# First layer: 32-row sums split over two column groups and ordered anew; attention layer: own scores as one row and a PE-made column

## Chip, cores and metric

The kernel runs on one core of one Trainium2 chip. The metric is the device time of one execution in microseconds, from the core's first to its last instruction and what lies around them. Before the change it is 7423.41 us, the median of three runs (7399.59 to 7478.59).

## What is computed

A graph network of two layers on 6250 nodes and 206250 edges, sorted by destination. The first layer makes a message for each edge and takes four statistics of it per destination node; the second is a convolution followed by an attention layer with two heads. Cut to what the change touches:

```python
z2 = concatenate([node_feat[src], node_feat[dst], edge_feat], -1)
e  = relu(z2 @ W_pre + b_pre)                 # per edge, 128 wide
deg = segment_sum(1, dst);  s = segment_sum(e, dst);  q = segment_sum(e * e, dst)
mx = segment_max(e, dst);   mn = segment_min(e, dst)
...
h = (x @ W).reshape(N, heads, C)              # attention layer
e = leaky(a_src[src] + a_dst[dst], 0.2)
m = segment_max(e, dst);  ex = exp(e - m[dst])
alpha = ex / segment_sum(ex, dst)[dst];  out = segment_sum(h[src] * alpha, dst)
```

## The kernel before

Edges are handled in chunks of 512 (four blocks of 128). A chunk's destinations lie in a window of 32 nodes (W = 32) that starts at the chunk's base. Each phase is written as one instruction stream per engine, all with the same helper `pipeline(engine, T, U, D, stages)`: a hardware loop whose body holds U unrolled iterations, and in each of these the listed stages run in the order of the list. A stage with lag L works in iteration i on chunk i - L. Engines meet through semaphores only; `j.slot(n)` is the buffer (chunk number modulo n), and `q` below is `j.slot(2)`. The order in a list is the order on that engine's queue, so whatever stands behind a waiting stage waits too.

**First layer (`phase_l0`, 404 chunks, U = 4).** POOL (`gather`, L597) fetches the source rows of a chunk with four indirect DMAs into `G`, which has four slots; gather of chunk j waits until `d2` of chunk j - 4 is done. SP loads edge features, the window's rows of `Btab`, indices and metadata in pairs of chunks; ACT issues the load of the scan masks (`masks`, L687).

- DVE, in this order: `base` (register load of the window base), `d2` (L618, adds Z and G into EE, lag 2), `d1` (L612, lag 0), `hot` (L626, the one-hot tiles `oh`, lag 3), `d3` (two scans L637 and L639 for the running maximum and minimum, lag 4), `d4a` and `d4b` (L653, add a 32-column window of results from PSUM tile TT into `acc`, lags 5 and 7).
- PE, in this order: `p4` (L793, lag 6), `p3a` and `p3b` (L780, transposes of the scan results into BK, lag 5), `p1` (L732, edge features times weights into Z, two banks, lag 1), `t1` (L750 transposes SN into TT, and L765 counts degrees, lag 5), `t2`, `p2` (L740 transposes EE for the scans, L744 sums by one-hot, lag 3).
- `p2` sums EE (value and square) over the chunk's four blocks into 32 rows of the PSUM tile SS, rows 2q * 32 on, 256 columns, one matmul after another into the same rows. `p4` does the same for the maximum and minimum out of BS into rows (2q + 1) * 32 on of the same tile. Each matmul in float32 shows as two records.
- ACT: `e1` (L708) and `e2` (L715) copy SS to SN, `a1` (L670, L672) applies relu and square, `a2a` and `a2b` (L692) copy BK to BS, `half` (L677) casts `oh`. Order: e1, a1, masks, e2, a2a, a2b, half.
- `t1` waits for e1, e2, `d4a` of the chunk before and `d4b`. `p1` of chunk j waits for `d2` of chunk j - 2.

**Attention layer (`phase_gat`, 408 chunks, U = 8).** POOL gathers into `Gt` (L1803, eight slots, gather of chunk j waits for `t5` of chunk j - 8). SP loads, in pairs, the metadata and, with L1787, the window's own scores `ad`, a column of 128 partitions with one float each. PE order: `t5` (L1978, L1979, L1982), `t4` (L1969), `t1` (L1951, transposes the masked scores M into MT, lag 1), `t3` (L1961, a matmul with one moving column), `t2` (L1957). `t5`, `t4` and `t1` each begin with two matmuls on zeros (L1942). DVE `highest` (L1847) reduces MT and raises the semaphore that `score` (L1852, adds `ad`) and ACT's `a1` (L1909, MT plus `ad` as bias) wait for.

Of the kernel before, what the change touches and what calls it, by code (L numbers as in the profile page):

```python
# [9 lines left out]
ALU = mybir.AluOpType  # L10
# [7 lines left out]
CH = 512  # L18
# [461 lines left out]
def phase_l0(nc, d, v):  # L480
# [10 lines left out]
    with ExitStack() as ph:  # L491
# [10 lines left out]
        ST = sbt(ph, "ST", [128, 2, 2, CH])  # L502
        BS = sbt(ph, "BS", [128, 2, 2, CH])
        SN = sbt(ph, "SN", [128, 2, 2, 128])
        Z = [pst(ph, f"Z{k}", [128, CH]) for k in range(2)]
        ET = [pst(ph, f"ET{k}", [128, CH]) for k in range(2)]
        SS = pst(ph, "SS", [128, 512])
        BK = [pst(ph, f"BK{k}", [128, CH]) for k in range(2)]
        TT = pst(ph, "TT", [128, 512])
        S1v = [TT[:, q * 64:q * 64 + 384].rearrange("p (a n) -> p a n", a=3)[:, :, 0:W] for q in range(2)]  # L510
        S2v = [TT[:, 160 + q * 64:416 + q * 64].rearrange("p (a n) -> p a n", a=2)[:, :, 0:W] for q in range(2)]
        l_we = sem("l_we")
        l_ms = [sem(f"l_ms{k}") for k in range(2)]
        l_md = [sem(f"l_md{k}") for k in range(2)]
# [87 lines left out]
        @blk.vector  # L602
        def _(e):
            e.memset(ST[:, :, :, :], 0.0).then_inc(s_i, 1)
            e.memset(SN[:, :, :, :], 0.0).then_inc(s_i, 1)
            e.wait_ge(s_i, 2)
            T = load_T(e, tb, 0)

            def d1(j):
                k = j.slot(4)  # L610
                wait_pair(e, l_db, j, 16)
                e.tensor_scalar(ZR[64:KW, k, :], dstb[64:KW, k, :], baseF[64:KW, ds(j.at(), 1)], nid[64:KW, 0:1],  # L612
                                ALU.subtract, ALU.is_equal).then_inc(s_zr, 1)

            def d2(j):
                wait(e, s_p1, j.at(1))
                wait(e, l_g[j.slot(4)], 64 * j.uses(4))
                e.tensor_tensor(EE[:, j.slot(4), 1, :], Z[j.slot(2)][:, :],  # L618
                                G[:, j.slot(4), :, :].rearrange("p s f -> p (s f)"), ALU.add).then_inc(s_d2, 1)
# [24 lines left out]
            def base(j):  # L644
                keep(e, regs, j, base_of(e, tb, j))

            def d4(j, S, n, lo, turn, s_out):
                b = kept(e, regs, j)
                wait(e, s_t1, turn)
                if not j.first(1):  # L650
                    wait(e, s_out, j.at())
                a = acc[:, lo:lo + n, ds(b, W)]
                e.tensor_tensor(a, a, S, ALU.add).then_inc(s_out, 1)  # L653

            def d4a(j):
                d4(j, S1v[j.slot(2)], 3, 0, j.at(1), s_d4a)

            def d4b(j):
                d4(j, S2v[j.slot(2)], 2, 3, j.at(3), s_d4b)

            pipeline(e, T, U, D, [(4, base), (2, d2), (0, d1), (3, hot), (4, d3), (5, d4a), (7, d4b)])

        @blk.scalar
        def _(e):
# [35 lines left out]
            def e1(j):  # L700
                wait(e, s_p2, j.at(1))
                if j.first(1):
                    e.wait_ge(s_i, 2)
                if not j.first(2):
                    wait(e, s_t1, j.at(-1))
                q = j.slot(2)
                p = slice(2 * q * W, (2 * q + 1) * W)
                e.copy(SN[p, q, :, :], SS[p, 0:256].rearrange("p (a n) -> p a n", a=2)).then_inc(s_e1, 1)  # L708

            def e2(j):  # L710
                wait(e, s_p4, j.at(1))
                wait(e, s_t1, j.at(1))
                q = j.slot(2)
                p = slice((2 * q + 1) * W, (2 * q + 2) * W)
                e.copy(SN[p, q, :, :], SS[p, 0:256].rearrange("p (a n) -> p a n", a=2)).then_inc(s_e2, 1)  # L715

            pipeline(e, T, U, D, [(5, e1), (2, a1), (2, masks), (6, e2), (5, a2a), (5, a2b), (3, half)])

        @blk.tensor
        def _(e):  # L720
            e.wait_ge(l_we, 64)
            e.wait_ge(s_i, 2)
            T = load_T(e, tb, 0)

            def p1(j):
                q, k = j.slot(2), j.slot(4)
                wait(e, s_zr, j.at(1))
                wait_pair(e, l_in, j, 48)
                if not j.first(2):
                    wait(e, s_d2, j.at(-1))  # L730
                for s in range(4):
                    mm = e.matmul(Z[q][:, s * 128:(s + 1) * 128], ZR[0:KW, k, s * 128:(s + 1) * 128], WB[0:KW, k, :],  # L732
                                  start=True, stop=True)
                mm.then_inc(s_p1, 1)

            def p2(j):
# [4 lines left out]
                mm.then_inc(s_p2t, 1)  # L741
                wait(e, s_oh, j.at(1))
                for s in range(4):
                    mm = e.matmul(SS[2 * q * W:(2 * q + 1) * W, 0:256], oh[:, k, s, :], EE[:, k, :, s * 128:(s + 1) * 128],  # L744
                                  start=(s == 0), stop=(s == 3))
                mm.then_inc(s_p2, 1)

            def halves(j):
                for a in range(2):
                    t = e.transpose(TT[:, (1 + a) * 128:(2 + a) * 128], SN[:, j.slot(2), a, :], ident[:, :])  # L750
                return t

            def turn(j):
# [7 lines left out]
            def t1(j):  # L761
                turn(j)
                wait(e, s_a1, j.at(1))
                for s in range(4):
                    mm = e.matmul(TT[:, 64 * j.slot(2):64 * j.slot(2) + W], onesb[:, :], ohb[:, j.slot(4), s, :], start=(s == 0), stop=(s == 3))  # L765
                mm.then_inc(s_t1, 1)

            def t2(j):
# [20 lines left out]
            def p4(j):  # L789
                q, k = j.slot(2), j.slot(4)  # L790
                wait(e, s_a2[1], j.at(1))
                for s in range(4):
                    mm = e.matmul(SS[(2 * q + 1) * W:(2 * q + 2) * W, 0:256], oh[:, k, 4 + s, :], BS[:, q, :, s * 128:(s + 1) * 128],  # L793
                                  start=(s == 0), stop=(s == 3))
                mm.then_inc(s_p4, 1)

            pipeline(e, T, U, D, [(6, p4), (5, p3a), (5, p3b), (1, p1), (5, t1), (7, t2), (3, p2)])
# [910 lines left out]
def phase_gat(nc, d, v):  # L1708
# [6 lines left out]
    with ExitStack() as ph:  # L1715
        meta = sbt(ph, "metat", [128, 8, 12], I32)
        G = sbt(ph, "Gt", [128, 8, 4, 130])
        ad = sbt(ph, "ad", [128, 8, 1])
        iob = sbt(ph, "iobt", [128, 2, W])
        neq = sbt(ph, "neqt", [128, 2, 4, W])  # L1720
        M = sbt(ph, "M", [128, 2, 4, W, 2])
        i2 = sbt(ph, "i2", [128, 2 * W])
        lr = sbt(ph, "lrt", [1, 2, 2 * W])
        TE = sbt(ph, "TE", [128, 2, 256])
# [48 lines left out]
        def _(e):  # L1773
            T = load_T(e, tb, 1)

            def load(j):
# [3 lines left out]
                c = pair_of(e, tb, j)  # L1780
                bases = base_of(e, tb, j), base_of(e, tb, Entry(j.i, j.o + 1))
                if not j.first(8):
                    wait_sync(e, s_a1, j.at(-6), s_sync)
                    wait_sync(e, s_lt0, j.at(-6), s_sync)
                e.dma_start(meta[:, k:k + 2, :], d["meta"][ds(c, 2), :, :].rearrange("a p s -> p a s")).then_inc(l_mt[k // 2], 16)
                for h in range(2):
                    e.dma_start(ad[:, k + h, :], ADT[ds(bases[h], W), :].rearrange("(a n) h -> a (n h)", a=1).to_broadcast([2, 2 * W])).then_inc(l_mt[k // 2], 16)  # L1787

            pipeline(e, T, U, D, [(0, load)])

# [18 lines left out]
        def _(e):  # L1809
# [34 lines left out]
            def highest(j):  # L1844
                q = j.slot(2)
                wait(e, s_t1, j.at(1))
                e.tensor_reduce(lt[:, q, 0:1], MT[q][:, 0:256], mybir.AxisListType.X, ALU.max).then_inc(s_mx, 1)  # L1847

            def score(j):
                k, q = j.slot(8), j.slot(2)  # L1850
                wait(e, s_mx, j.at(1))
                e.tensor_tensor(lt[:, q, 1:2], lt[:, q, 0:1], ad[:, k, :], ALU.add).then_inc(s_lt0, 1)  # L1852

            def leak_score(j):
                q = j.slot(2)
# [45 lines left out]
        def _(e):  # L1901
            T = load_T(e, tb, 1)

            def a1(j):
                k, q = j.slot(8), j.slot(2)
                wait(e, s_mx, j.at(1))
                if not j.first(2):
                    wait(e, s_ex, j.at(-1))
                e.activation(TE[:, q, :], MT[q][:, 0:256], ACT.Identity, bias=ad[:, k, 0:1]).then_inc(s_a1, 1)  # L1909

            def a2(j):
                wait(e, s_df, j.at(1))
# [23 lines left out]
        def _(e):  # L1936
# [5 lines left out]
                    e.matmul(bank[:, :], zw[:, :], zm[:, :], start=True, stop=True)  # L1942

            def t1(j):
                q = j.slot(2)
                wait(e, s_m, j.at(1))
                if not j.first(2):
                    wait(e, s_a1, j.at(-1))
# [1 line left out]
                for s in range(2):  # L1950
                    m = e.transpose(MT[q][:, s * 128:(s + 1) * 128],  # L1951
                                    M[:, q, 2 * s:2 * s + 2, :, :].rearrange("p s n h -> p (s n h)"), ident[:, :])
                m.then_inc(s_t1, 1)

            def t2(j):
# [309 lines left out]
```

## Time and profile before

| | before |
|---|---|
| median of 3 runs | 7423.41 us (7399.59 to 7478.59) |
| profiled execution | 7439.93 us |
| span of the profiled execution | 7438.1 us, 138193 instructions |
| PE, PEld, DVE, ACT, POOL busy | 80%, 54%, 58%, 35%, 51% of the span |
| mean granted PE clock | 0.825 of full speed |
| first layer, first to last scan (L637) | 159.7 to 3264.2 us, 404 chunks |
| attention layer, first to last leak (L1880) | 4683.8 to 7301.3 us, 408 chunks |
| DMA | 504.34 MB in 531416 packets, 328647 of them under 512 B |

How to read it: PE is matmul and PEld is weight load, which overlap; DVE, ACT, POOL and SP are the vector, scalar, gpsimd and sync engines. Busy time counts no register, branch or semaphore instructions. Starts of PE records are as taken and their ends are modelled. "idle before <- X" is what released an engine after idle time: "issue" is nothing that the profile shows, "remote" a semaphore event that does not match the end of a record.

### The profile page before, as it was taken

The numbers are of one execution on the slowest core, as the hardware profiler recorded it, in microseconds if no ns is written. First come the engines' busy times: TensorE is split into PE (matmuls) and PEld (weight loads), VectorE is DVE, ScalarE is ACT, GpSimd is POOL, SyncE is SP. The second block draws the span as 40 slices with busy tenths as digits, with TensorE's granted clock in tenths as the row PEclk, the third lists the DMA queues.
The fourth block names the chain that finished last, engine by engine and source line by source line (L and its number), as shares of the span: only waits on it lengthen the run. The fifth ranks groups of instructions, "written<-read, shape, count | busy, mean of one in ns | idle before, by whom it ended". The sixth has DMA issues, their size and how long they took to land. (4 is left out here: it accounts for less than half of the span.)

```text
span 7438.1 us, 138193 instructions
## 1 busy us (share of the span) xinstructions
PE 5932.0 (80%) x33074; PEld 3979.9 (54%) x33278; DVE 4305.5 (58%) x13323; ACT 2602.5 (35%) x6777; POOL 3768.2 (51%) x3867
## 2 busy tenths in 40 slices
PE   3888888888888888876778776588788788788884
PEld 3555555555555555543566664355555555555553
DVE  4555556555555555556666665455555555555557
ACT  1444444444434444431322224233333323333335
POOL 3555555554445555521455552566656656556652
PEclk7898989998888889998888887677777767767776
DMA  5333333333333333333111111222222222222222
GB/s 143 96 96 96 96 97 99 100 97 95 95 91 96 96 96 96 96 87 90 34 39 38 39 39 27 41 43 43 43 42 44 43 41 43 41 42 43 43 42 46
DMA packets 531416, 504.34 MB, mean 68 GB/s; under 512 B 328647, under 2 KB 390672, under 8 KB 531023
## 3 DMA queue, kind: packets, MB, share of 16 engines
q0 software_dynamic: 122832, 255.14, 15.1%
q1 hardware_dynamic: 337654, 130.31, 8.0%
q10 hardware_dynamic: 70794, 117.58, 4.8%
q14 instruction: 112, 0.92, 0.0%
q8 instruction: 24, 0.39, 0.0%
HBM read 476.98 MB, written 25.63 MB: 68 GB/s over the span
## 5 line engine op out<-in xcount | busy, mean ns | idle before, releaser
L597 POOL DMA_INDIRECT G<-Atab,ms x1616 | 1581.1, 978 | 1561.9 <-DVE EE L618 920.7
L1803 POOL DMA_INDIRECT Gt<-TAB,metat x1632 | 1570.4, 962 | 1168.0 <-issue 449.7
L793 PE MATMUL SS<-BS,oh 128*32 128x256 f32 x3232 | 899.5, 428 | 123.9 <-ACT BS L692 98.7
L744 PE MATMUL SS<-EE,oh 128*32 128x256 f32 x3232 | 921.4, 431 | 93.7 <-issue 54.7
L1287 POOL DMA_INDIRECT Gc<-XS,metac x560 | 538.6, 962 | 496.9 <-issue 197.7
L653 DVE TENSOR_TENSOR acc<-acc,TT 128x64 f32 (+1 forms) x808 | 178.1, 233 | 1026.1 <-remote 787.1
L744 PEld LDWEIGHTS SS<-EE,oh 128*32 128x32 f32 x3232 | 354.7, 120 | 506.1 <-issue 272.8
L793 PEld LDWEIGHTS SS<-BS,oh 128*32 128x32 f32 x3232 | 359.1, 121 | 442.0 <-ACT BS L692 141.2
L1982 PE MATMUL SR<-P,Gt 128*128 128x64 f32 x3264 | 565.9, 326 | 21.7 <-issue 20.8
L670 ACT ACTIVATE EE<-EE 128x512 f32<-128x512 f32 x404 | 254.5, 630 | 868.4 <-DVE EE L618 712.3
L1888 DVE TENSOR_TENSOR acc<-acc,SR 128x64 f32 (+1 forms) x816 | 178.3, 218 | 636.7 <-remote 433.0
L1982 PEld LDWEIGHTS SR<-P,Gt 128*128 128x128 f32 x3264 | 499.1, 232 | 55.0 <-issue 22.5
L1432 ACT COPY acc<-CP 128x300 f32<-128x300 f32 x690 | 285.1, 428 | 668.3 <-PE CP L1470 523.2
L637 DVE TENSOR_TENSOR_SCAN ST<-mm,ST,ET 128x512 f32<-128x512 bf16 x404 | 514.9, 1274 | 1.2 <-issue 0.7
L692 ACT COPY BS<-BK 128x512 f32<-128x512 f32 x808 | 439.2, 588 | 202.6 <-remote 169.6
L639 DVE TENSOR_TENSOR_SCAN ST<-mm,ST,ET 128x512 f32<-128x512 bf16 x404 | 507.1, 1255 | 0.0
L732 PE MATMUL Z<-WB,ZR 96*128 96x128 f32 x3232 | 436.5, 278 | 70.0 <-issue 70.0
L1942 PE MATMUL PT<-zm,zw 128*128 128x512 bf16 x614 | 270.8, 502 | 270.5 <-ACT EX L1925 234.9
L1470 PE MATMUL CP<-O 128*128 128x300 bf16 x1380 | 335.3, 331 | 189.3 <-ACT acc L1432 84.0
L1445 PE MATMUL OT<-acc 128*128 128x180 f32 x2300 | 482.9, 337 | 0.5 <-ACT acc L1432 0.5
L780 PE MATMUL BK<-ident,ST 128*128 128x128 f32 x3232 | 456.7, 284 | 13.6 <-issue 13.6
L780 PEld LDWEIGHTS BK<-ident,ST 128*128 128x128 f32 x3232 | 356.1, 144 | 200.3 <-issue 199.5
(292 smaller groups left out, 10785.7 us busy)
## 6 DMA issues: line engine op xcount, KB each, us to landing
mm<-MM ACTq DMA_DIRECT2D x202, 512.0 KB
ZR<-in_eft SPq DMA_DIRECT2D x202, 256.0 KB
Gt<-TAB,metat POOLq DMA_INDIRECT x1632
tb<-DF SPq DMA_DIRECT2D x202, 128.0 KB
G<-Atab,ms POOLq DMA_INDIRECT x1616
dq<-DQ SPq DMA_DIRECT2D x12, 768.0 KB, 5.9
Gc<-XS,metac POOLq DMA_INDIRECT x560
ad<-ADT SPq DMA_DIRECT2D x408, 0.5 KB
```

The source lines that it names most:

```text
L597: e.indirect_dma_start(G[:, k, s, :], None, Atab, bass.IndirectOffsetOnAxis(ap=ms[:, k, s:s + 1], axis=0)).then_inc(l_g[k], 16)
L637: e.tensor_tensor_scan(ST[:, q, 0, :], mm2[:, k // 2, 0, ds(k % 2 * CH, CH)], ET[q][:, :], ST[:, 1 - q, 0, CH - 1:CH], ALU.mult, ALU.max)
L639: e.tensor_tensor_scan(ST[:, q, 1, :], mm2[:, k // 2, 1, ds(k % 2 * CH, CH)], ET[q][:, :], ST[:, 1 - q, 1, CH - 1:CH], ALU.max, ALU.min).t ...
L692: e.copy(BS[:, q, a, :], BK[a][:, :]).then_inc(s_a2[a], 1)
L732: mm = e.matmul(Z[q][:, s * 128:(s + 1) * 128], ZR[0:KW, k, s * 128:(s + 1) * 128], WB[0:KW, k, :], start=True, stop=True)
L744: mm = e.matmul(SS[2 * q * W:(2 * q + 1) * W, 0:256], oh[:, k, s, :], EE[:, k, :, s * 128:(s + 1) * 128], start=(s == 0), stop=(s == 3))
L780: mm = e.transpose(BK[a][:, s * 128:(s + 1) * 128], ST[:, q, a, s * 128:(s + 1) * 128], ident[:, :])
L793: mm = e.matmul(SS[(2 * q + 1) * W:(2 * q + 2) * W, 0:256], oh[:, k, 4 + s, :], BS[:, q, :, s * 128:(s + 1) * 128], start=(s == 0), stop=( ...
L1287: e.indirect_dma_start(G[:, k, s, :], None, XS, bass.IndirectOffsetOnAxis(ap=meta[:, k, s:s + 1], axis=0)).then_inc(l_g[k], 16)
L1445: mm = e.matmul(OT[k][:, 0:DB], acc[:, 0, h * 128:(h + 1) * 128], C[k][:, h, :], start=(h == 0), stop=(h == NB - 1))
L1803: e.indirect_dma_start(G[:, k, s, :], None, TAB, bass.IndirectOffsetOnAxis(ap=meta[:, k, s:s + 1], axis=0)).then_inc(l_g[k], 16)
L1982: m = e.matmul(SR[q][:, 0:2 * W], G[:, k, s, 0:128], P[:, q, s * 2 * W:(s + 1) * 2 * W], start=(s == 0), stop=(s == 3))
```

## The change

In the first layer:

- `p2` and `p4` send even blocks to one group of 32 rows and odd blocks to the next, so each leaves two partial sums. `p4` gets a PSUM tile of its own, SX; its bank comes from Z, which now has one bank instead of two, so `p1` of chunk j waits for `d2` of chunk j - 1.
- The transposes of SN become matmuls with I2, a 128 x 64 tile that holds the identity folded in two, which adds the two partial sums while it transposes. e1 and e2 copy 64 rows instead of 32.
- DVE's list starts with `d4a` and `d4b`, with lags 6 and 8 instead of 5 and 7. ACT's order becomes e1, a1, masks, half, a2a, a2b, e2.

In the attention layer the own scores are loaded as one row of one partition, twice over; `t1` adds a matmul of that row with a single 1, which makes the column in MT[:, 256]; DVE copies it to `adc` behind `highest`; `score` and `a1` use `adc`. SP waits for `t1` instead of `a1` and `score`.

```diff
-        Z = [pst(ph, f"Z{k}", [128, CH]) for k in range(2)]
+        I2 = sbt(ph, "I2", [128, 2, W])
+        Z = pst(ph, "Z", [128, CH])
+        SX = pst(ph, "SX", [128, 512])
...
-            pipeline(e, T, U, D, [(4, base), (2, d2), (0, d1), (3, hot), (4, d3), (5, d4a), (7, d4b)])
+            pipeline(e, T, U, D, [(6, d4a), (8, d4b), (4, base), (2, d2), (0, d1), (3, hot), (4, d3)])
...
-            pipeline(e, T, U, D, [(5, e1), (2, a1), (2, masks), (6, e2), (5, a2a), (5, a2b), (3, half)])
+            pipeline(e, T, U, D, [(5, e1), (2, a1), (2, masks), (3, half), (5, a2a), (5, a2b), (6, e2)])
...
-                if not j.first(2):
-                    wait(e, s_d2, j.at(-1))
+                if not j.first(1):
+                    wait(e, s_d2, j.at())
...
-                    mm = e.matmul(SS[2 * q * W:(2 * q + 1) * W, 0:256], oh[:, k, s, :], EE[:, k, :, s * 128:(s + 1) * 128],
-                                  start=(s == 0), stop=(s == 3))
+                    r = 2 * q + s % 2
+                    mm = e.matmul(SS[r * W:(r + 1) * W, 0:256], oh[:, k, s, :], EE[:, k, :, s * 128:(s + 1) * 128],
+                                  start=(s < 2), stop=(s >= 2))
...
-                    t = e.transpose(TT[:, (1 + a) * 128:(2 + a) * 128], SN[:, j.slot(2), a, :], ident[:, :])
+                    t = e.matmul(TT[:, (1 + a) * 2 * W:(2 + a) * 2 * W], SN[:, j.slot(2), a, :],
+                                 I2[:, :, :].rearrange("p a n -> p (a n)"), start=True, stop=True)
...
-                    mm = e.matmul(SS[(2 * q + 1) * W:(2 * q + 2) * W, 0:256], oh[:, k, 4 + s, :], BS[:, q, :, s * 128:(s + 1) * 128],
-                                  start=(s == 0), stop=(s == 3))
+                    r = 2 * (1 - q) + s % 2
+                    mm = e.matmul(SX[r * W:(r + 1) * W, 0:256], oh[:, k, 4 + s, :], BS[:, q, :, s * 128:(s + 1) * 128],
+                                  start=(s < 2), stop=(s >= 2))
...
-        ad = sbt(ph, "ad", [128, 8, 1])
+        ad = sbt(ph, "ad", [1, 8, 2, 2 * W])
+        adc = sbt(ph, "adc", [128, 2, 1])
...
-                    e.dma_start(ad[:, k + h, :], ADT[ds(bases[h], W), :].rearrange("(a n) h -> a (n h)", a=1).to_broadcast([2, 2 * W])).then_inc(l_mt[k // 2], 16)
+                    e.dma_start(ad[:, k + h, :, :], ADT[ds(bases[h], W), :].rearrange("(a n) h -> a (n h)", a=1).unsqueeze(1).to_broadcast([1, 2, 2 * W])).then_inc(l_mt[k // 2], 16)
...
+                e.tensor_copy(adc[:, q, :], MT[q][:, 256:257]).then_inc(s_mx, 1)
...
-                e.activation(TE[:, q, :], MT[q][:, 0:256], ACT.Identity, bias=ad[:, k, 0:1]).then_inc(s_a1, 1)
+                e.activation(TE[:, q, :], MT[q][:, 0:256], ACT.Identity, bias=adc[:, q, 0:1]).then_inc(s_a1, 1)
...
+                m = e.matmul(MT[q][:, 256:257], ad[:, k, :, :].rearrange("a t n -> a (t n)"), ones[0:1, 0:1],
+                             start=True, stop=True)
```

## Rows read from the trace of the kernel before

**Rows 1.** Stretches: length; PE, PEld, DVE, ACT, POOL busy; granted clock; DMA share, GB/s.

```profile
1200.00:1600.00 400.00, 341.76 (x2207) 218.49 (x2206) 234.13 (x366) 168.57 (x368) 206.43 (x211) 0.93 0.37 97
...
5600.00:6000.00 400.00, 321.54 (x1535) 212.42 (x1567) 223.52 (x946) 123.65 (x440) 242.64 (x252) 0.78 0.21 43
6000.00:6400.00 400.00, 331.88 (x1485) 220.91 (x1512) 215.78 (x911) 120.71 (x422) 234.49 (x245) 0.70 0.21 42
```

**Rows 2.** Groups by shape, 1000 to 2400 us: busy, mean ns | idle before, releasers.

```profile
L744 PE MATMUL SS<-EE,oh 128*32 128x256 f32 x1452 | 416.2, 433 | 34.5 <-issue 22.5 <-DVE oh L626 11.2
L793 PE MATMUL SS<-BS,oh 128*32 128x256 f32 x1455 | 408.7, 431 | 53.6 <-ACT BS L692 42.3 <-issue 11.2
...
L692 ACT COPY BS<-BK 128x512 f32<-128x512 f32 x362 | 196.6, 588 | 88.5 <-remote 74.5 <-PE BK L780 8.6 <-issue 1.8
...
L750 PE MATMUL TT<-ident,SN 128*128 128x128 f32 x362 | 71.6, 274 | 8.4 <-issue 8.4
```

**Rows 3.** Waits, 1000 to 2400 us (181 chunks): total us, times, longest.

```profile
POOL G L597 <- DVE EE L618: 402.5, 99, 5.4
DVE acc L653 <- remote: 356.3, 85, 6.9
...
DVE acc L653 <- PE TT L765: 95.6, 38, 4.6
```

**Rows 4.** Timeline of PE at 1500 us: start, us, engine, line, what.

```profile
1500.57 1.27 PE L744 MATMUL SS<-EE,oh 128*32 128x256 f32 x5
...
1501.68 0.38 PE L744 MATMUL SS<-EE,oh 128*32 128x256 f32 x1
...
1501.71 0.38 PE L793 MATMUL SS<-BS,oh 128*32 128x256 f32 x1
```

**Rows 5.** Timeline, all engines, from 1525 us: how work resumes.

```profile
1525.31 0.51 DVE L653 TENSOR_TENSOR acc<-acc,TT 128x96 f32 x2 [3.20 <-remote]
1526.16 1.06 PE L732 MATMUL Z<-WB,ZR 96*128 96x128 f32 x8
1526.51 0.69 DVE L618 TENSOR_TENSOR EE<-Z,G 128x512 f32<-128x512 f32 x1 [0.70 <-issue]
...
1527.99 1.12 POOL L597 DMA_INDIRECT G<-Atab,ms  x1 [3.67 <-DVE EE L618]
1528.21 1.27 DVE L637 TENSOR_TENSOR_SCAN ST<-mm,ST,ET 128x512 f32<-128x512 bf16 x1
1528.35 1.91 PE L744 MATMUL SS<-EE,oh 128*32 128x256 f32 x8 [0.33 <-DVE oh L626]
```

**Rows 6.** Timeline, all engines, 1534 to 1541 us: a wait told "remote".

```profile
1534.63 0.25 PE L765 MATMUL TT<-ohb,onesb 128*128 128x32 bf16 x4
...
1538.51 0.95 POOL L597 DMA_INDIRECT G<-Atab,ms  x1 [0.30 <-issue]
...
1541.14 0.51 DVE L653 TENSOR_TENSOR acc<-acc,TT 128x96 f32 x2 [6.08 <-remote]
```

**Rows 7.** Groups by shape, attention, 5000 to 7000 us, as in rows 2.

```profile
L1961 PE MATMUL NL<-neg,ln 1*128 1x1 f32 x622 | 146.7, 302 | 137.7 <-DVE ln L1868 99.5 <-issue 38.1
...
L1922 ACT COPY nl<-NL 128x1 f32<-128x1 f32 x312 | 49.1, 157 | 86.2 <-remote 57.3 <-PE NL L1961 20.9 <-issue 8.0
```

**Rows 8.** Waits, attention, 5000 to 7000 us (311 chunks), as in rows 3.

```profile
ACT P L1931 <- remote: 349.8, 141, 6.0
...
POOL Gt L1803 <- remote: 236.8, 86, 3.3
POOL Gt L1803 <- PE SR L1982: 225.1, 99, 3.4
```

**Rows 9.** DMA, 5000 to 7000 us: a queue's packets, MB, share; then issues.

```profile
q1 hardware_dynamic: 82862, 2.09, 2.4%
...
ad<-ADT SPq DMA_DIRECT2D x311, 0.5 KB
```

More of the change, by code:

```diff
@@ L504, in phase_l0 @@
         SN = sbt(ph, "SN", [128, 2, 2, 128])
-        Z = [pst(ph, f"Z{k}", [128, CH]) for k in range(2)]
+        I2 = sbt(ph, "I2", [128, 2, W])
+        Z = pst(ph, "Z", [128, CH])
         ET = [pst(ph, f"ET{k}", [128, CH]) for k in range(2)]
         SS = pst(ph, "SS", [128, 512])
+        SX = pst(ph, "SX", [128, 512])
         BK = [pst(ph, f"BK{k}", [128, CH]) for k in range(2)]
         TT = pst(ph, "TT", [128, 512])
-        S1v = [TT[:, q * 64:q * 64 + 384].rearrange("p (a n) -> p a n", a=3)[:, :, 0:W] for q in range(2)]
-        S2v = [TT[:, 160 + q * 64:416 + q * 64].rearrange("p (a n) -> p a n", a=2)[:, :, 0:W] for q in range(2)]
+        S1v = [TT[:, q * W:q * W + 6 * W].rearrange("p (a n) -> p a n", a=3)[:, :, 0:W] for q in range(2)]
+        S2v = [TT[:, (3 - q) * W:(7 - q) * W].rearrange("p (a n) -> p a n", a=2)[:, :, 0:W] for q in range(2)]
         l_we = sem("l_we")
@@ L605, in _ @@
             e.memset(SN[:, :, :, :], 0.0).then_inc(s_i, 1)
-            e.wait_ge(s_i, 2)
+            halves = ident[:, :].rearrange("p (a h n) -> p a h n", a=2, h=2)
+            e.tensor_tensor(I2[:, :, :], halves[:, :, 0, :], halves[:, :, 1, :], ALU.add).then_inc(s_i, 1)
+            e.wait_ge(s_i, 3)
             T = load_T(e, tb, 0)
@@ L617, in d2 @@
                 wait(e, l_g[j.slot(4)], 64 * j.uses(4))
-                e.tensor_tensor(EE[:, j.slot(4), 1, :], Z[j.slot(2)][:, :],
+                e.tensor_tensor(EE[:, j.slot(4), 1, :], Z[:, :],
                                 G[:, j.slot(4), :, :].rearrange("p s f -> p (s f)"), ALU.add).then_inc(s_d2, 1)
@@ L702, in e1 @@
                 if j.first(1):
-                    e.wait_ge(s_i, 2)
+                    e.wait_ge(s_i, 3)
                 if not j.first(2):
@@ L706, in e1 @@
                 q = j.slot(2)
-                p = slice(2 * q * W, (2 * q + 1) * W)
+                p = slice(2 * q * W, (2 * q + 2) * W)
                 e.copy(SN[p, q, :, :], SS[p, 0:256].rearrange("p (a n) -> p a n", a=2)).then_inc(s_e1, 1)
@@ L713, in e2 @@
                 q = j.slot(2)
-                p = slice((2 * q + 1) * W, (2 * q + 2) * W)
-                e.copy(SN[p, q, :, :], SS[p, 0:256].rearrange("p (a n) -> p a n", a=2)).then_inc(s_e2, 1)
-            pipeline(e, T, U, D, [(5, e1), (2, a1), (2, masks), (6, e2), (5, a2a), (5, a2b), (3, half)])
+                p = slice(2 * (1 - q) * W, 2 * (2 - q) * W)
+                e.copy(SN[p, q, :, :], SX[p, 0:256].rearrange("p (a n) -> p a n", a=2)).then_inc(s_e2, 1)
+            pipeline(e, T, U, D, [(5, e1), (2, a1), (2, masks), (3, half), (5, a2a), (5, a2b), (6, e2)])
         @blk.tensor
@@ L721, in _ @@
             e.wait_ge(l_we, 64)
-            e.wait_ge(s_i, 2)
+            e.wait_ge(s_i, 3)
             T = load_T(e, tb, 0)
@@ L728, in p1 @@
                 wait_pair(e, l_in, j, 48)
-                if not j.first(2):
-                    wait(e, s_d2, j.at(-1))
+                if not j.first(1):
+                    wait(e, s_d2, j.at())
                 for s in range(4):
-                    mm = e.matmul(Z[q][:, s * 128:(s + 1) * 128], ZR[0:KW, k, s * 128:(s + 1) * 128], WB[0:KW, k, :],
+                    mm = e.matmul(Z[:, s * 128:(s + 1) * 128], ZR[0:KW, k, s * 128:(s + 1) * 128], WB[0:KW, k, :],
                                   start=True, stop=True)
@@ L764, in t1 @@
                 for s in range(4):
-                    mm = e.matmul(TT[:, 64 * j.slot(2):64 * j.slot(2) + W], onesb[:, :], ohb[:, j.slot(4), s, :], start=(s == 0), stop=(s == 3))
+                    mm = e.matmul(TT[:, W * j.slot(2):W * j.slot(2) + W], onesb[:, :], ohb[:, j.slot(4), s, :], start=(s == 0), stop=(s == 3))
                 mm.then_inc(s_t1, 1)
@@ L1782, in load @@
                 if not j.first(8):
-                    wait_sync(e, s_a1, j.at(-6), s_sync)
-                    wait_sync(e, s_lt0, j.at(-6), s_sync)
+                    wait_sync(e, s_t1, j.at(-6), s_sync)
                 e.dma_start(meta[:, k:k + 2, :], d["meta"][ds(c, 2), :, :].rearrange("a p s -> p a s")).then_inc(l_mt[k // 2], 16)
                 for h in range(2):
-                    e.dma_start(ad[:, k + h, :], ADT[ds(bases[h], W), :].rearrange("(a n) h -> a (n h)", a=1).to_broadcast([2, 2 * W])).then_inc(l_mt[k // 2], 16)
+                    e.dma_start(ad[:, k + h, :, :], ADT[ds(bases[h], W), :].rearrange("(a n) h -> a (n h)", a=1).unsqueeze(1).to_broadcast([1, 2, 2 * W])).then_inc(l_mt[k // 2], 16)
             pipeline(e, T, U, D, [(0, load)])
@@ L1846, in highest @@
                 wait(e, s_t1, j.at(1))
-                e.tensor_reduce(lt[:, q, 0:1], MT[q][:, 0:256], mybir.AxisListType.X, ALU.max).then_inc(s_mx, 1)
+                e.tensor_reduce(lt[:, q, 0:1], MT[q][:, 0:256], mybir.AxisListType.X, ALU.max)
+                e.tensor_copy(adc[:, q, :], MT[q][:, 256:257]).then_inc(s_mx, 1)
             def score(j):
@@ L1851, in score @@
                 wait(e, s_mx, j.at(1))
-                e.tensor_tensor(lt[:, q, 1:2], lt[:, q, 0:1], ad[:, k, :], ALU.add).then_inc(s_lt0, 1)
+                e.tensor_tensor(lt[:, q, 1:2], lt[:, q, 0:1], adc[:, q, :], ALU.add).then_inc(s_lt0, 1)
             def leak_score(j):
@@ L1944, in t1 @@
             def t1(j):
-                q = j.slot(2)
+                k, q = j.slot(8), j.slot(2)
                 wait(e, s_m, j.at(1))
@@ L1952, in t1 @@
                                     M[:, q, 2 * s:2 * s + 2, :, :].rearrange("p s n h -> p (s n h)"), ident[:, :])
+                if j.o % 2 == 0:
+                    wait(e, l_mt[k // 2], 48 * j.uses(8))
+                m = e.matmul(MT[q][:, 256:257], ad[:, k, :, :].rearrange("a t n -> a (t n)"), ones[0:1, 0:1],
+                             start=True, stop=True)
                 m.then_inc(s_t1, 1)
```

## The prediction

> **What bounds the kernel now.** I read the busy time by stretch first, then the groups, the waits, and the timeline of single chunks. By stretches no engine is full [rows 1]: in the first layer PE is busy 342 of 400 us, DVE 234, POOL 206; in attention PE 322 to 332, POOL 235 to 243. The first layer takes about 3104 us for 404 chunks, 7.7 us each, and attention 2618 us for 408, 6.4 us each; the rest is untouched.
>
> The timeline says what the shares do not. A gather of a chunk is four calls of 0.95 us with 0.30 us between them, 5.0 us, so POOL alone would need 404 x 5.0 = 2020 us for the first layer. The missing 1080 us are stops: POOL waits for DVE's d2, in 1000 to 2400 us 99 times for 402.5 us, about 4 us each [rows 3]. Around a stop [rows 5]: d4a and d4b at 1525.31, then 0.70 us in which DVE loads the base register, then d2 from 1526.51 to 1527.20, and POOL starts at 1527.99. What holds d4a is t1, and here two kinds of wait must be kept apart. 38 waits of 2.5 us end with t1's own record, 95.6 us in all; 85 waits of 4.2 us, 356.3 us, end "remote" [rows 3]. One of these: t1's record ends at 1534.88, POOL gathers until 1539.46, and DVE moves at 1541.14 [rows 6]. So PE's signals arrive late while gathers are in flight, and arrive together about 1.7 us behind the last call. Attention shows it too: ACT waits 349.8 us "remote" for transposes, and POOL stands 236.8 + 225.1 us for PE's t5 in 311 chunks, 1.49 us a chunk [rows 8]; 5.0 + 1.49 is the 6.4 us pace. So both phases are a ring: gathers, a late signal from PE, DVE (or directly POOL), gathers. PE's length counts only where its record, and not the late signal, comes last.
>
> **The change, first layer.** *p2 and p4.* A whole p2 alone takes 1.91 us for its eight records [rows 5], 0.21 us from start to start. Two 32-row sums into different row groups already run side by side where p2 meets p4: L744 starts at 1501.68 and L793 at 1501.71, while each keeps its own 0.21 us step [rows 4]. With even and odd blocks in two groups I expect four steps instead of eight: 1.91 - 4 x 0.21 = 1.05 us. That is -0.86 us each for p2 and p4, -1.7 us a chunk where they stand apart, and about -0.9 us where they overlap today. The mean record of 0.43 us [rows 2] is latency and not pitch; I expect it to stay or grow a little.
>
> The Trainium skill (TensorEngine Tiling (Array Packing), Theoretical Speedup) promises up to four times for a result dimension of 32. By it the two sums together could fall to a quarter when all four groups run at once, some 0.9 us a chunk for both. Two at once are seen [rows 4], four in no row, and my sum keeps to two.
>
> *halves.* Two transposes (274 ns mean, [rows 2]) become two float32 matmuls of 64 columns, each two records with a full 128-column weight load. The nearest row is L732, eight such records in 1.06 us [rows 5], 0.13 us each. So 4 x 0.13 = 0.5 for about 0.25 us: +0.25 us. The copies e1 and e2 take 64 partitions x 256 columns now; L692 copies 128 x 512 in 588 ns [rows 2], so they cannot cost more than that, and they lie beside PE's next stages: nothing. Net on PE: -0.65 us (overlapping) to -1.5 us (apart), I take -1.1 us.
>
> *One Z bank.* p1(j) now stands behind d2(j - 1). Today p1 starts at 1526.16 and d2 ends at 1527.20 [rows 5], so p1, t1 and the transposes that the scan waits for come 1.1 us later, and the scan, at 1528.21, some 0.9 us. It is behind the start of the gathers, which hide it: the following d2 at about 1531.5 may slip by 1 us and still beats their end at 1533. If that cover fails, 0.9 us on each of some 220 stops in the phase (99 x 404 / 181) is +200 us.
>
> *Order on DVE.* The new list is the old one rotated: behind d3 still come d4a, d4b, base, d2. Only the branch back moves to where DVE waits anyway. What stands ahead of d2 is 0.70 us [rows 5]; if the branch, once in four chunks, costs as much and is hidden now, that is -70 us, and I take 0. On ACT half (a cast of 128 columns) changes places with e2 (a copy of 256): a2a comes no later. No new DMA, and the I2 setup is one operation.
>
> *What reaches the end.* The 38 waits that end with t1's record shrink by 1.1 us: 42 us per 181 chunks, x 404 / 181 = -93 us. Of the 85 late ones some will vanish because PE posts before the gathers close the way; one in six of 85 x 4.2 us is 60 us, x 2.23 = -134 us. That share is a choice: below it lies 0, above it half (-400 us). Against this I charge half of the Z price, +100 us. Sum: -127 us, I take -130. Bounds: -600 us (PE's whole 1.5 us a chunk) and +200 us.
>
> **The change, attention.** *PE.* The one-column matmul is like L1961: two records of 302 ns, 0.58 us at half clock and about 0.3 at full [rows 7]. How much of PE reaches the pace I read from two stretches: from granted clock 0.78 to 0.70 PE slows by 11%, and calls fall from 252 to 245, 2.8% [rows 1]. A quarter, then: 0.45 x 0.25 x 408 = +46 us. Bounds 0 and 0.58 x 408 = +237 us. *DVE.* A copy of one column, nearest ACT's 157 ns [rows 7], sits ahead of score and a1; by the same quarter +16 us, bounds 0 and +64. *SP.* It now waits for a PE signal that can be late by up to 6 us, but loads six chunks ahead; nothing. The load itself goes from 128 packets of 4 bytes to 2 of 256 bytes. In 2000 us that is 311 x 128 = 39808 of q1's 82862 packets [rows 9], which fall in the midst of the gathers. They take 2.4% of the DMA engines at most, so as work they are nothing. If they help to hold up PE's signals, some of the 1.49 us a chunk (608 us in the phase) comes back; no row separates them from gathers, so 0 to half, -300 us; nearer to 0, a tenth: -60 us. Attention comes out at 0.
>
> The Trainium skill (DMA: Bandwidth & Descriptors, the table at its head) wants transfers of 512 B or more and calls smaller ones read-modify-write. By it 256 B rows would still be small, so the gain would only be that of their number.
>
> Sum: 7438 - 130 = 7308 us for a profiled span, 7310 for its time of 7440. The median of the runs shown is 17 us below the profiled time, so I forecast 7293 us.
>
> **Rivals.** (A) *Much faster*: with PE shorter a second and third chunk get signalled ahead of the closing, and the fewer packets open attention. Half of the late waits of the first layer (-400) with a third of attention's stops (-200), less the costs of 100 us: 7423 - 500 = 6920 us, and up to 7180 us with less of both. For: L793 and L744 already interleave; against: release instants follow the end of POOL's calls, not PE. (B) *Nothing*: PE's saved time turns into waiting for the same late signals, 7380 to 7430 us. For: 85 of the 123 waits for t1 are late ones. This includes that odd and even blocks in one stream don't overlap. (C) *Slower*: the single Z bank. If the d2 after next then misses the end of the gathers, each stop grows by 0.9 us, +200, against -93: 7530 us. It decides if p1 is released more than 1 us later than today at most stops; for it speaks that d2 itself needs p1 and the gather, against it the 1.5 us of cover. (D) *Attention's PE work on the path*: +237 + 64 - 130 gives 7590 us; the two stretches speak against it [rows 1].
>
> **Chances.** My forecast (7180 to 7370) 0.45, A 0.15, B 0.25, C 0.11, D 0.04. I give 7293 us, range 7080 to 7460: it takes in B and the near part of A, and leaves out A's far part, C and D. What a measurement here can tell from no change is 1%, 74 us, below 7349 or above 7497. Faster: A, and 0.40 of the forecast, 0.55. Slower: most of C and D, 0.13. Within: 0.32.
>
> **What would show it.** p2 and p4 with eight records in about 1.05 us, starts in pairs 0.03 us apart. L653's waits on L765 shrinking, "remote" ones still there. POOL stops for d2 near 4 us but fewer than 99 in 181 chunks. L732 behind L618 at every resumption. In attention a new PE record like L1961, q1 packets nearly halved, the pace near 6.4 us. It is wrong if the L744 steps stay single, if POOL's stops grow past 4.5 us (then C), or if attention's pace moves by more than 0.2 us (the packets or PE).

## Result and profile after

The changed kernel takes 7474.18 us against 7429.82 us, 35 runs of each: a ratio of 1.0056 (95% interval 1.0042 to 1.0070). That lies within the 1% that the prediction counts as no change, though the interval is above 1; it is a small loss where a gain of 130 us was forecast, and 14 us outside the range. A second comparison (e9, below) gave 1.0046 (1.0024 to 1.0068). The profiled execution took 7530 us and has a span of 7528.5 us, 90 us above that of before. It lies above all 35 timed runs (at most 7518 us), and the medians are only 44 us apart, so the lengths of phases below overstate the loss.

By phases, from the first to the last scan and from the first to the last leak: the first layer went from 3104 to 3084 us, attention from 2618 to 2710 us, and what lies between them from 1420 to 1430 us. Stretches of the changed kernel, columns as in rows 1 (the last column pair is DMA share and GB/s):

```profile
1200.00:1600.00 400.00, 289.79 (x2263) 213.41 (x2261) 233.13 (x363) 167.16 (x359) 200.00 (x205) 0.80 0.36 95
5600.00:6000.00 400.00, 329.43 (x1592) 227.65 (x1622) 214.19 (x953) 120.75 (x416) 227.86 (x239) 0.73 0.19 41
6000.00:6400.00 400.00, 329.76 (x1581) 227.60 (x1610) 217.82 (x967) 120.84 (x421) 229.65 (x242) 0.74 0.19 41
```

In the first layer PE is busy 290 of 400 us instead of 342, and POOL makes 205 calls instead of 211: PE's relief is real and the pace is not better. The granted clock fell too, from 0.93 to 0.80 in this stretch and from 0.90 to 0.80 over the whole first layer, and records that the change left alone got longer: the transposes into BK from 284 to 317 ns and the products into Z from 278 to 298 ns on average over the execution. So part of PE's time that the split saved went into slower records. In attention there are 239 and 242 calls for 252 and 245 [rows 1].

PE at one place of the first layer, where p2 and p4 meet (start, us, line, what):

```profile
1504.36 0.41 PE L749 MATMUL SS<-EE,oh 128*32 128x256 f32 x2
1504.38 0.41 PE L800 MATMUL SX<-BS,oh 128*32 128x256 f32 x2
1504.60 0.39 PE L749 MATMUL SS<-EE,oh 128*32 128x256 f32 x2
1504.62 0.39 PE L800 MATMUL SX<-BS,oh 128*32 128x256 f32 x2
...
1505.06 0.39 PE L800 MATMUL SX<-BS,oh 128*32 128x256 f32 x2
```

Sixteen records, both sums whole, start within 0.7 us, and the last ends after 1.09 us. All four groups of 32 rows run at once, each with its own step of 0.21 us; before, the two sums met only by pairs [rows 4]. The Trainium skill (TensorEngine Tiling (Array Packing), Theoretical Speedup) gives up to four times for a result dimension of 32. The trace agrees: one sum alone took 1.91 us before [rows 5], two would take 3.82 us, and both together now take 1.09 us, 3.5 times less. This is at a granted clock of 1.00; at 0.50 the step is 0.43 us (at 1511.66 and 1512.09 us in the same trace).

Waits of the first layer, 1000 to 2400 us (181 chunks as before):

```profile
POOL G L599 <- DMA ms<-in_meta: 251.1, 42, 7.0
DVE acc L657 <- PE TT L771: 249.1, 87, 6.5
POOL G L599 <- DVE EE L622: 238.2, 66, 5.1
...
DVE acc L657 <- remote: 170.2, 50, 6.2
```

Before, in the same stretch, the line for the indices was this:

```profile
POOL G L597 <- DMA ms<-in_meta: 83.4, 16, 6.4
```

POOL's stops for d2 fell from 402.5 to 238.2 us [rows 3], and its stops for the indices of the gathers rose from 83.4 to 251.1 us. The sum is 489 us against 486 us. POOL is the pacemaker, and what it stands still has not changed.

Attention, the new instructions and POOL's waits (5000 to 7000 us, 301 chunks instead of 311), two views of the changed kernel:

```profile
L1963 PE MATMUL MT<-ones,ad 1*128 1x1 f32 x604 | 141.3, 301 | 0.0
```

```profile
POOL Gt L1810 <- remote: 288.0, 106, 3.3
POOL Gt L1810 <- PE SR L1994: 244.5, 103, 3.9
```

The matmul's mean record is 301 ns, as in the nearest row. Its two records together take 0.38 us at full clock (132 ns from start to start, then 245 ns) and 0.58 us at half clock (235, then 347 or 348 ns). The stops for t5 went from 185, 461.9 us, in 311 chunks [rows 8] to 209, 532.5 us, in 301. Each is as long as before, 2.5 us; there are more of them.

### The profile page after: what moved, and what is told of

It reads as the page before. It is cut to its first block and busy times, and to the rows that moved or that the text cites. A ratio compares the mean times of both kernels' runs of the same rounds, so it can differ in the third digit from the quotient of the medians.

```text
span 7528.5 us, 141859 instructions
## 1 busy us (share of the span) xinstructions
PE 5662.9 (75%) x34702; PEld 4093.3 (54%) x34906; DVE 4355.5 (58%) x13732; ACT 2635.8 (35%) x6777; POOL 3741.0 (50%) x3867
## 5 line engine op out<-in xcount | busy, mean ns | idle before, releaser
L1810 POOL DMA_INDIRECT Gt<-TAB,metat x1632 | 1554.8, 953 | 1266.9 <-issue 433.4
L736 PE MATMUL Z<-WB,ZR 96*128 96x128 f32 x3232 | 497.8, 298 | 275.7 <-DVE EE L622 139.8
L749 PE MATMUL SS<-EE,oh 128*32 128x256 f32 x3232 | 599.1, 491 | 35.4 <-issue 33.8
L800 PE MATMUL SX<-BS,oh 128*32 128x256 f32 x3232 | 583.7, 496 | 31.6 <-ACT BS L696 18.0
L736 PEld LDWEIGHTS Z<-WB,ZR 96*128 96x128 f32 x3232 | 446.3, 212 | 283.3 <-issue 253.5
L786 PEld LDWEIGHTS BK<-ident,ST 128*128 128x128 f32 x3232 | 424.2, 164 | 241.6 <-issue 237.4
L786 PE MATMUL BK<-ident,ST 128*128 128x128 f32 x3232 | 531.9, 317 | 5.4 <-issue 3.2
L755 PE MATMUL TT<-I,SN 128*128 128x64 f32 x1624 | 291.0, 275 | 305.7 <-issue 304.7
L1364 DVE TENSOR_SCALAR O<-iotaD,VA 128x128 bf16<-128x128 f16 x1380 | 340.3, 247 | 225.7 <-PE CP L1477 91.3
```

The costliest lines, as they stand in the source:

```text
L736: mm = e.matmul(Z[:, s * 128:(s + 1) * 128], ZR[0:KW, k, s * 128:(s + 1) * 128], WB[0:KW, k, :], start=True, stop=True)
L749: mm = e.matmul(SS[r * W:(r + 1) * W, 0:256], oh[:, k, s, :], EE[:, k, :, s * 128:(s + 1) * 128], start=(s < 2), stop=(s >= 2))
L786: mm = e.transpose(BK[a][:, s * 128:(s + 1) * 128], ST[:, q, a, s * 128:(s + 1) * 128], ident[:, :])
L800: mm = e.matmul(SX[r * W:(r + 1) * W, 0:256], oh[:, k, 4 + s, :], BS[:, q, :, s * 128:(s + 1) * 128], start=(s < 2), stop=(s >= 2))
L1810: e.indirect_dma_start(G[:, k, s, :], None, TAB, bass.IndirectOffsetOnAxis(ap=meta[:, k, s:s + 1], axis=0)).then_inc(l_g[k], 16)
```

## Experiments

All ratios are against before in the same comparison. Before itself came out at two levels: 7430 to 7448 us in the first comparison and in that of e6 to e9, 7271 to 7284 us in all others. They are called the 7440 level and the 7270 level here, and the parts weigh differently on them. The expectations speak of slow and quick chips; that it is the chip which differs is not shown, since the record gives the same chip number for e6 to e9 (7448 us) and for e14 to e17 (7271 us), and does not say whether that is one chip.

**The two layers apart.** e1 has the first layer of the change, e2 its attention layer.

> The first layer of the changed kernel, the attention layer of the old one. In the profiled pair the first layer went from 3104 to 3084 us and attention from 2618 to 2710 us. Theory G (the ring of gathers and late PE signals): PE's saved time comes back as waiting, so this is 0.997 of before, about 7405 us, range 7370 to 7430. Rival P (the second part hides a gain of the first, since attention lost 92 us in one execution and the median lost only 44): this alone would be 0.990 to 0.994, 7355 to 7385 us.

> The old first layer, the changed attention layer. Theory: the whole loss is here, 1.008 to 1.012 of before, 7490 to 7520 us, attention from first to last leak about 2690 us instead of 2618. Rival (the loss in attention is chance of one execution): 1.000 to 1.003.

Before took 7272 us here. e1: 0.9882 (0.9859 to 0.9905). e2: 1.0262 (1.0234 to 1.0290). The first layer takes 2960 us in e1, and about 3025 in e2 and e3, which leave it alone; attention takes 2746 us in e2 and 2540 in e1. So the change is a small gain and a loss, and both are larger than theory G thought. Runs again:

> The changed kernel once more, on one chip with the three parts of the first layer. If the two layers add up as the earlier runs say (0.9882 for the first layer alone, 1.0262 for attention alone), it is their product, 1.014, and more than the 1.0056 of the first comparison. Rival: they don't add up, and 1.006 stands.

> The changed attention layer alone, once more, because its 1.0262 and the 0.9882 of the first layer alone came from a chip on which the old kernel takes 7272 us, and the whole change reads 1.005 on chips where it takes 7430 to 7448 us. Theory V (the gathers' pace differs from chip to chip, and where they are slower more of PE's work is hidden): on a chip of 7430 or more 1.008 to 1.015, on one of 7270 again 1.026. Rival (chance): 1.02 to 1.03 anywhere.

> The changed first layer alone, once more. By theory V 0.992 to 0.996 on a slow chip and 0.988 on a quick one; the product with the attention layer alone should be 1.005 on a slow chip.

> The changed attention layer alone beside it on the same chip: 1.026 where before takes about 7270 us, 1.008 to 1.015 where it takes about 7440 us.

e9, beside a before of 7448 us: 1.0046. e12 and e13, beside one of 7281 us: 1.0264 (1.0232 to 1.0296) and 0.9921 (0.9892 to 0.9949). e19, beside 7284 us: 1.0254 (1.0227 to 1.0281). The parts are steady at the 7270 level; their product there is 1.014 to 1.018, more than the 1.005 at the 7440 level. The whole change was never run at the 7270 level, nor the changed attention alone at the 7440 level. But e9's attention phase is 2703 us, where the old attention in the same comparison takes 2635 us in e6, 2636 in e7 and 2659 in e8: +44 to +69 us, not +200. So the same attention part costs less at the 7440 level. Why is open: theory V's reason, slower gathers, does not show in the calls, whose usual length is 0.95 us at both levels.

**What costs in attention.** e3 adds only the matmul, e4 takes away only the small packets, e16 adds only the copy, e18 gives SP its old waits back:

```diff
 e3, end of t1
+                m = e.matmul(MT[q][:, 256:257], ones[0:1, :], ones[0:1, 0:1], start=True, stop=True)
                 m.then_inc(s_t1, 1)
 e4
-                    e.dma_start(ad[:, k + h, :], ADT[ds(bases[h], W), :].rearrange("(a n) h -> a (n h)", a=1).to_broadcast([2, 2 * W])).then_inc(l_mt[k // 2], 16)
+                    e.dma_start(ad[:, k + h, :, :], ADT[ds(bases[h], W), :].rearrange("(a n) h -> a (n h)", a=1).unsqueeze(1).to_broadcast([1, 2, 2 * W])).then_inc(l_mt[k // 2], 16)
...
+            e.memset(adc[:, :], 0.0).then_inc(s_i, 1)
...
-                e.tensor_tensor(lt[:, q, 1:2], lt[:, q, 0:1], ad[:, k, :], ALU.add).then_inc(s_lt0, 1)
+                e.tensor_tensor(lt[:, q, 1:2], lt[:, q, 0:1], adc[:, :], ALU.add).then_inc(s_lt0, 1)
...
-                e.activation(TE[:, q, :], MT[q][:, 0:256], ACT.Identity, bias=ad[:, k, 0:1]).then_inc(s_a1, 1)
+                e.activation(TE[:, q, :], MT[q][:, 0:256], ACT.Identity, bias=adc[:, 0:1]).then_inc(s_a1, 1)
...
 e16, highest
-                e.tensor_reduce(lt[:, q, 0:1], MT[q][:, 0:256], mybir.AxisListType.X, ALU.max).then_inc(s_mx, 1)
+                e.tensor_reduce(lt[:, q, 0:1], MT[q][:, 0:256], mybir.AxisListType.X, ALU.max)
+                e.tensor_copy(adc[:, q, :], MT[q][:, 255:256]).then_inc(s_mx, 1)
 e18, SP of e2
-                    wait_sync(e, s_t1, j.at(-6), s_sync)
+                    wait_sync(e, s_a1, j.at(-6), s_sync)
+                    wait_sync(e, s_lt0, j.at(-6), s_sync)
```

> Before, plus only the one-column float32 matmul into MT[:, 256] behind the two transposes, ones times one; its result is read by nothing, and the load of the own scores as a column of 128 partitions, the waits of SP and the DVE instructions stay as before. Theory W (PE's work ahead of the signal that highest waits for costs): 0.3 to 0.6 us of PE in a chunk, 408 chunks, a third to a half on the path: +50 to +120 us, 1.007 to 1.016. Rival S (SP's wait on a PE signal costs, not the work): 1.000 to 1.003 here.

> Before, with the own scores loaded as one row of two packets and never used: score and a1 add a constant column of zeros, so the own scores are left out of the attention scores. No extra work on PE or DVE, SP's waits as before. 128 packets of 4 bytes fewer for each chunk. Theory (packets take 2.4% of the DMA engines and hold up nothing): 0.998 to 1.002. Rival Q (they help to hold up PE's signals in the midst of the gathers, and fewer of them give back a tenth or more of the 608 us of stops): 0.992 or less, under 7370 us.

> Before, plus only a DVE copy of one column of MT behind highest, with the signal for score and a1 on the copy as in the change; its result is unused. The attention layer alone was 1.026 and the matmul alone 1.020 on one chip, the packets 1.000. If the copy is the rest: 1.004 to 1.007. If SP's wait on t1 is the rest: 1.000 to 1.002.

> The changed attention layer alone, but SP waits for a1 and score of chunk j - 7 as before instead of t1 (both come behind t1, so the row is free then too). On a chip of about 7270 us the changed attention layer is 1.026 and the matmul alone 1.020 to 1.021. If SP's wait on a late PE signal is the rest: 1.018 to 1.022. If not: 1.026, and the rest is matmul and copy in a chain.

All at the 7270 level. e3: 1.0201 (1.0174 to 1.0229). e4: 1.0003 (0.9984 to 1.0021); rival Q falls. e16: 0.9988 (0.9971 to 1.0004), so the copy costs nothing. e18: 1.0232 (1.0200 to 1.0264), against 1.0254 for e19 beside it: the intervals overlap, so whether SP's wait is part of the remaining half percent stays open. The matmul is about four fifths of the loss. By the medians it costs +157 us in e3 and +159 us in e15 (below), 0.39 us for each of 408 chunks; in e3's profiled execution, the longest of its six, attention is +190 us (2734 us for about 2545). Its own time is 0.38 to 0.58 us. So most of it reaches the pace, not a quarter.

How it does so: POOL of e3, attention (start, us, idle before and its releaser):

```profile
5317.20 0.96 POOL L1803 DMA_INDIRECT Gt<-TAB,metat  x1 [2.73 <-remote]
...
5325.72 0.95 POOL L1803 DMA_INDIRECT Gt<-TAB,metat  x1 [3.68 <-PE SR L1983]
...
5332.24 0.95 POOL L1803 DMA_INDIRECT Gt<-TAB,metat  x1 [1.81 <-PE SR L1983]
```

Before, a like stretch shows stops only every second chunk:

```profile
5308.07 0.95 POOL L1803 DMA_INDIRECT Gt<-TAB,metat  x1 [2.63 <-remote]
...
5320.70 0.96 POOL L1803 DMA_INDIRECT Gt<-TAB,metat  x1 [2.76 <-PE SR L1982]
...
5333.14 0.95 POOL L1803 DMA_INDIRECT Gt<-TAB,metat  x1 [2.56 <-PE SR L1982]
```

Eight calls, 10.0 us, then a stop of 2.6 us is the rule before. With the matmul a stop often falls behind four calls (5317.20 to 5325.72 to 5332.24 us). Counted in POOL's timelines from 5000 to 7000 us, stops that come four calls after the last one are none in e1, 52 in e14, 94 in e15, 116 in e3 and 138 in e2; the attention phases of these five take 2540, 2600, 2701, 2734 and 2746 us, in the same order. Before has 21, at the 7440 level. The waits of e1 (old attention) and e3 (with the matmul), both 5000 to 7000 us, count them; first e1, then e3:

```profile
POOL Gt L1810 <- PE SR L1989: 234.5, 104, 2.9
POOL Gt L1810 <- remote: 167.7, 70, 2.6
```

```profile
POOL Gt L1803 <- PE SR L1983: 376.1, 148, 3.8
...
POOL Gt L1803 <- remote: 165.8, 65, 3.0
```

174 stops in 322 chunks (1289 calls) become 213 in 298 (1193 calls). From 0.54 to 0.71 a chunk, times 408 and 2.5 us, is +173 us, near the +190 us of the same trace. In the changed kernel, 0.59 to 0.69 gives +102 us, for +92.

**Where in PE's order.** e14 puts the same matmul at the head of t4, into PSUM tile PT and before the wait for EX; e15 is e3 beside it.

```diff
 t4
                 q = j.slot(2)
+                e.matmul(PT[q][:, 256:257], ones[0:1, :], ones[0:1, 0:1], start=True, stop=True)
                 wait(e, s_ex, j.at(1))
```

> Before, plus the same one-column float32 matmul, its result unused, at the head of t4, ahead of its wait for EX, where PE stands idle at times (172 us in 311 chunks), instead of at the end of t1. Theory D (the delay of the signal of t1 costs, since highest, score and t2 hang on it): less than half of what the matmul at the end of t1 costs on the same chip. Rival O (PE's occupancy costs wherever it is, since t5's signal to POOL comes that much later): the same as there, within 0.003.

> The matmul at the end of t1 once more, beside the one in t4. On a chip where before takes about 7280 us: 1.018 to 1.022. On one of about 7440 us: 1.004 to 1.010.

Before 7271 us. e14: 1.0107 (1.0084 to 1.0130). e15: 1.0212 (1.0189 to 1.0235). Half the price at the other place, so the place counts, and rival O falls. Whether it is less than half, as theory D asked, the intervals do not tell. What makes the place cheaper is open: the signal of t1, the idle time in front of t4, or the clock. The granted clock over attention is 0.78 in e14 and 0.71 in e15, and most records of the added matmul ran at full clock in the one (median 266 ns) and at half clock in the other (347 ns).

**PE's zeros.** e10 and e11 run one matmul on zeros instead of two at the head of t1: `warm(MT[q], 1)`. A matmul on zeros writes nothing that is used. e10 is e2 with that edit, e11 is before with it.

> The changed attention layer alone, with one matmul on zeros fewer ahead of the transposes of t1: PE has 0.21 to 0.43 us less ahead of the signal, about what the one-column matmul adds. If PE's length ahead of that signal is the price: 0.99 to 1.003. Rival (the extra DVE copy, or SP's wait on t1, is the price): no better than the run beside it without this edit. Rival (the zeros hold up PE's clock): slower than that, with a lower granted clock.

> Before, with one matmul on zeros fewer in t1 of attention. Theory W (each tenth of PE time in t1 is on the path): 408 x 0.3 us = -120 us, 0.984 to 0.992. Rival (before is held by the gathers, only more PE hurts): 0.998 to 1.002. Rival (clock): granted clock in attention under 0.70 and 1.00 or more.

Before 7281 us. e10: 1.0231 (1.0207 to 1.0255), e12 beside it 1.0264, and the two intervals overlap. e11: 1.0055 (1.0037 to 1.0072). Granted clock over attention: 0.61 in both, for 0.72 in e12 and 0.76 in e13, which has the old attention. PE then is busy 2372 us of attention in e11 for 2127 in e13. Theory W's -120 us is wrong: with one matmul on zeros less the clock is lower, and the rest takes longer. With the one-column matmul at the end of t1 the clock is lower too, 0.71 (e3) for 0.76 (e4), so a part of its price may be clock. In the rows of before, 0.78 to 0.70 went with 2.8% fewer calls [rows 1]; at that rate 0.05 less would be about 45 us, an estimate, of the +157. No run holds the clock fixed, so this rival stands.

**The first layer by parts.** e6 has only the new lists of DVE and ACT. e7 has only the single Z bank. e8 is e1 with the old lists.

```diff
 e7
-        Z = [pst(ph, f"Z{k}", [128, CH]) for k in range(2)]
+        Z = pst(ph, "Z", [128, CH])
...
-                if not j.first(2):
-                    wait(e, s_d2, j.at(-1))
+                if not j.first(1):
+                    wait(e, s_d2, j.at())
...
```

> The first layer with the new lists of DVE and ACT alone (d4a and d4b first with one lag more, half and e2 exchanged); sums, Z banks and attention as before. Theory (the cyclic order is the same, only the branch moves): 0.996 to 1.001. Rival (the order makes the gain of 0.9882): 0.990.

> Before, with one Z bank only, so p1 stands behind d2 of the chunk before; no split, no new order. Theory Z (the single bank gives back a good part of what the split saves): +50 to +150 us, 1.007 to 1.02. Rival (the 1.5 us of cover hides it): 0.999 to 1.003.

> The first layer of the changed kernel with the old lists of DVE and ACT: split sums, I2, SX and one Z bank, old order. If the split makes the gain: 0.988 to 0.992. If the order makes it: 1.000.

Before 7448 us. e6: 0.9958 (0.9938 to 0.9978), -31 us. e7: 1.0115 (1.0093 to 1.0137), +86 us. e8: 0.9950 (0.9931 to 0.9969), -37 us. If the parts add up, the split alone is -37 - 86 = -123 us and the whole first layer -68 us; no run has the split with two Z banks. e9's first layer takes 3044 us, 60 less than before's 3104. The waits of e7 from 160 to 3260 us, first layer:

```profile
DVE acc L653 <- remote: 956.1, 218, 10.5
POOL G L597 <- DVE EE L618: 865.1, 212, 5.7
...
POOL G L597 <- DMA ms<-in_meta: 287.9, 50, 6.4
```

DVE's "remote" waits are 956 us there, 787 us in before over the same stretch, while those that end with t1's own record fell from 206 to 101 us. POOL's stops for d2 fell as well, from 920.7 us; those for the indices rose, from 138.6 us. Both kinds together went from 1059 to 1153 us, +94 for the +82 us of the phase (3187 for 3104). So the single bank alone brings more waits for indices, without the split. Over the first layer the granted clock is 0.90 in e6, 0.88 in e7 and 0.81 in e8 and e9: it is the split that lowers it. What that costs was not tried.

**The waits for indices.** e17 is e1 with SP's load of the gather indices one pair ahead: `pipeline(e, T, U, D, [(4, load_dst), (0, load_ms), (2, loads)])`, where `load_ms` is the first part of `loads`; the other loads of a pair so stand behind the next pair's indices in SP's queue.

> The changed first layer with the old attention layer, and SP loads the indices of the gathers one pair ahead of the loads that wait for p1 (order in SP: md, indices, the rest). In the changed kernel POOL stood 493 us for these indices, before 139 us. If they are late because SP hangs on p1, which the single Z bank and the late signals hold: 10 to 30 us quicker than the changed first layer alone, 0.980 to 0.990 of before. Rival (they are late because the gathers before them free their slots late, or a stop ends on d2 at once anyway): 0.988 to 0.996, as without it.

Before 7271 us. 0.9973 (0.9961 to 0.9985), where e1 and e13 without it gave 0.9882 and 0.9921 in other comparisons of the same level. Its waits, 1000 to 2400 us:

```profile
POOL G L605 <- DVE EE L628: 450.1, 116, 5.0
```

No wait for indices is left, and those for d2 are 450.1 us; in e1 the two are 175.7 + 273.2 = 449 us. The name of the last releaser changed and the standstill did not. So removing the waits for indices, 493 us over the changed kernel's first layer, gives nothing back.

No kernel beat e1, the new first layer with the old attention: 0.9882 and, again as e13, 0.9921, both at the 7270 level.

## Why the prediction was wrong

The forecast was -130 us and the measured change +44 us. Three terms were wrong: how much of attention's new PE work reaches the pace, what fewer packets give back, and what the first layer's relief of PE gives back. The numbers at the 7440 level, where the result was taken, are the ones to hold against it.

*"A quarter, then: 0.45 x 0.25 x 408 = +46 us"* is the step that turned a forecast gain into a loss. It took the drift between two stretches at clock 0.78 and 0.70 as a measure of how much of PE reaches the pace. That drift slows all of PE's work, and does not price one place; the matmul stands at the end of t1, ahead of the signal that highest waits for. The drift held the mechanism already: POOL's timeline has no stop behind four calls from 5600 to 6000 us and twelve from 6000 to 6400 us. An addition in front of t1's signal brings more such stops, 2.5 us each. e3 and e15 price the matmul at +157 and +159 us at the 7270 level by their medians (+190 us in e3's trace), inside the bound of +237 us that I had given for it, and e14 shows half of that at another place. The price of 0.3 us at full clock was low as well: it is 0.38 us.

*The packets*, taken at -60 us: nothing, by e4. The copy, taken at +16 us: nothing, by e16. So attention was set at 0 and is +92 us in the profiled pair, +44 to +69 us beside e6 to e8, and +186 to +191 us by the medians of e2, e12 and e19 at the 7270 level. Rival D, with a chance of 0.04, had the right mechanism for attention; its +301 us for it is three times what the result's own level shows. The sign of being wrong that I had named came: attention's pace moved by 92 / 408 = 0.23 us.

*The first layer*, taken at -130 us, is the larger part of the miss: -20 us in the profiled pair, -60 us in e9's trace, -68 us by the sum of e6 and e8; at the 7270 level -57 to -86 us (e13, e1). Within it the step "eight to four" is right, and better than that, four groups at once. PE's busy time in the phase fell from 2642 to 2234 us, 1.0 us a chunk for the 1.1 forecast. The Z bank, charged at +100, is +86 us. The order, taken at 0, is -31 us, inside its -70. The term that failed is *"What reaches the end"*: the split was set at -93 - 134 = -227 us, and about -123 us is left, if the parts add up. The -134 rests on "one in six" of the late waits, a choice without a row; the -93 rests on waits that end with t1's own record, and those did not shrink: "remote" ones fell from 356.3 to 170.2 us in the stretch, those on t1's record rose from 95.6 to 249.1 us, and POOL's standstill stayed the same. The fall of the granted clock, 0.90 to 0.80 over the phase, stood in no term. How much of the missing relief is clock and how much is late signals is open. That PE's signals come late while gathers are in flight, and in a burst behind them, is contradicted by no run; what holds them was not tried.

*L732 behind L618* came true: L736 waits for L622, 33 times for 58.5 us from 1000 to 2400 us. *q1 packets nearly halved* came true: 42280 in the same 2000 us for 82862 [rows 9], for no time.

*Rival B*, nothing gained from PE's relief, with 0.25, describes the first layer of the profiled pair best, and 7474 us came to lie between the times of B and D. That the time missed the range by only 14 us is luck: the first layer's gain and attention's loss, each mis-sized, nearly cancel.

## To carry over

Find the pacemaker, here a gather engine whose stops take about 2.5 us each in attention, and count its stops per unit of work. Work added on another engine showed up here as more such stops, and its price depended on the place; a share read from a drift over all of the engine's work did not price it. When a wait shrinks, sum all waits of the pacemaker before believing it: here 402 us turned into 238 us and the difference stood under another name. When work is taken from PE, compare the granted clock of the phase before and after. A change of two parts wants each run alone, for the good part was hidden behind the bad one.

## What was not expected

- Four groups of 32 rows run at once, their starts within 0.04 us, with the same 0.21 us step as one alone.
- A one-column float32 matmul takes 0.38 us in its two records at full clock and 0.58 us at half clock. At the end of t1 the granted clock over attention is 0.71 with it and 0.76 without (e3, e4); at the head of t4 it is 0.78 (e14). One matmul of 512 columns on zeros less goes with 0.61 (e11), and the kernel gets slower by 0.55%.
- With the split the granted clock over the first layer is 0.80 to 0.82, for 0.88 to 0.93 without (after, e8, e9, e1, e13; e7, before, e6, e2).
- 2 packets instead of 128 of 4 bytes for each chunk, with nothing else changed in work: 1.0003 (e4).
- The same kernel takes 7272 us in one comparison and 7448 us in another; the cause was not found.
